# Two-layer graph attention: U combine moved next to the L combine, sign slots released by the L matmuls, heads of two batches in pairs, layer 1's projections over 14 slots

## The chip, the cores and the metric

The kernel runs on one core of one Trainium2 chip. The metric is device time in microseconds (us), lower is better. "PE" is TensorE, "PEld" its weight loads, "DVE" VectorE, "ACT" ScalarE, "POOL" GpSimd, "SP" SyncE.

## The reference

Two graph-attention layers, each followed by a residual and a layer norm, for 8 batches of 2048 nodes with 256 features and 4 heads of 64. Cut to what matters:

```python
f = (einsum('bni,oi->bno', x, W) + b).reshape(B, N, H, c)          # projection
s_src, s_dst = einsum('bnhc,hc->bnh', f, a_src), einsum('bnhc,hc->bnh', f, a_dst)
logits = leaky_relu(s_src[:, :, None] + s_dst[:, None, :], 0.2)    # [b, i, j, h]
probs = softmax(where(adj == 1, logits, -big), axis=2)
x = layernorm(x + einsum('bijh,bjhc->bihc', probs, f))             # layer 0
# layer 1: the same with its own W and a, and elu() on the sum before the residual
```

## The kernel before, in words

**The exponential is split by the sign of the logit.** The leaky relu has one slope where `s_src + s_dst` is positive and another where it is negative, so exp of it is a product of a factor of i and a factor of j on either side. For each pair of nodes only the sign and the adjacency are needed, as one bit each. A "unit" is one head of one layer of one batch: 8 x 2 x 4 = 64 units (list `UNIT`, L41 to L50). A unit has `J` = 8 "slots", each with 256 source nodes j, so there are 512 slots. In a slot:

- ACT makes two tiles of signs, `L8[slot % 4]`, from `sB` and `sd` (L468, two instructions), and may write a ring slot again when PE has ended both products of the slot four before (`pair_done`, L466).
- DVE masks them with the adjacency words `M`: `lower_mask` (L714) in place in `L8`, and `upper_mask` (L722) from `M` and `L8` into `G8`. DVE runs `lower_mask(slot)`, then `upper_mask(slot - 1)`, then the side jobs of that slot (L765 to L770). So the G mask of a slot stands behind the L mask of the next one.
- PE multiplies 64 blocks of `L8` with `V` into banks 0 to 2 ("L matmuls", then `l_used`), then 64 blocks of `G8` with `V` into banks 3 to 5 ("G matmuls", then `pair_done`), both on L361, and after them its side jobs of the slot.

Behind a unit DVE reads its sums: the **L combine** (L640, three instructions, `tt` = L sums x E) and the **U combine** (L644, three instructions, adds the sums of the G matmuls). The next unit's first L matmul waits for the L combine to read the bank (`l_free`), its first G matmul for the U combine (`u_free`). Then DVE divides (L653, L654), adds the residual (layer 0: L666; layer 1: elu with ACT's L421 and DVE's L672, L673), and behind the fourth head come the statistics (L678), ACT's reciprocal root (L429, L431) and the normalisation (layer 0 on DVE, L705; layer 1 on ACT, L437, 16 instructions).

**Side jobs stand in tables by slot,** one table for each engine, and each engine runs its own in order. A "stream" is the projection of one layer of one batch: 8 transposes T (PE L326, copied by ACT L404), 16 products P (PE L334, read by DVE L573 and L575), then S (the `s` values, for `sB`), a maximum, `exponents` on DVE (L586 to L589) and their exp on ACT (L416). M jobs transpose the next batch's adjacency (PE L347) and insert it in `M` (DVE L557); ahead of them DVE clears the old bit (L566). DVE takes a P or M job two slots behind PE (`LAG_DVE`), ACT a T or S job three slots behind (`LAG_ACT`). T, P, S and M share two banks in turn, so a job waits until the job two before it has been read.

```python
if l == 0:
    start, slots = (J * (n0 - 3), 14)
else:
    start, slots = J * (n0 - 2) + 3, 6
span(stream_jobs(s), start, slots, PE_JOBS)
last = start + slots - 1
```

Here `n0` is the unit at which the stream's layer begins. Units repeat in **rounds** of eight with the same jobs; position 0 is the first head of layer 0 of a new batch. Units 12 to 19, 20 to 27, 28 to 35, 36 to 43 and 44 to 51 are whole rounds; below, the round of units 36 to 43 and its neighbours stand for all. Heads of layer 0 of batch b+1 stand at positions 0, 2, 4, 5 and heads of layer 1 of batch b at 1, 3, 6, 7.

Of the kernel before, what the change touches and what calls it, by code (L numbers as in the profile page):

```python
# [21 lines left out]
def gat_kernel(nc, x, adj, w0, b0, a0, w1, a1_src, a1_dst, out):  # L22
    B, N, D = x.shape
# [6 lines left out]
    J = T // 2  # L30
    GROUPS = T // 2
    WORDS = N // 2
    RING = 4
# [7 lines left out]
    UNIT = [(0, 0, h) for h in range(H)]  # L41
    for it in range(B - 1):
        up, down = [(it + 1, 0, h) for h in range(H)], [(it, 1, h) for h in range(H)]
        if it == 0:
            UNIT += up[:3] + down[:2] + up[3:] + down[2:]
        elif it == B - 2:
            UNIT += up[:1] + down[:1] + up[1:] + down[1:]
        else:
            UNIT += [up[0], down[0], up[1], down[1], up[2], up[3], down[2], down[3]]
    UNIT += [(B - 1, 1, h) for h in range(H)]  # L50
    AT = {u: n for n, u in enumerate(UNIT)}
    UNITS = len(UNIT)
# [11 lines left out]
    def span(jobs, start, slots, table):  # L64
        for i, job in enumerate(jobs):
            table.setdefault(start + i * slots // len(jobs), []).append(job)

    PE_JOBS, DVE_JOBS, ACT_JOBS, POOL_JOBS, SP_JOBS = {}, {}, {}, {}, {}

    def put(table, slot, *job):  # L70
        table.setdefault(slot, []).append(job)
# [3 lines left out]
    def stream_jobs(s):  # L75
        jobs = [("T", s, 0)]
        for g in range(GROUPS):
            if g + 1 < GROUPS:
                jobs.append(("T", s, g + 1))
            jobs += [("P", s, 2 * g), ("P", s, 2 * g + 1)]  # L80
        return jobs

    for s, (b, l) in enumerate(STREAM):
        n0 = AT[b, l, 0]
        if s == 0:
            continue
        if l == 0:
            start, slots = (J * (n0 - 3), 14)
        else:
            start, slots = J * (n0 - 2) + 3, 6  # L90
        span(stream_jobs(s), start, slots, PE_JOBS)
        last = start + slots - 1
        put(PE_JOBS, last + 2, "S", s)
        put(DVE_JOBS, last + LAG_DVE, "max", s)
        put(POOL_JOBS, last + LAG_DVE, "max", s)
        put(DVE_JOBS, last + LAG_DVE + 2, "exponents", s)
        put(ACT_JOBS, last + LAG_DVE + 2, "exp", s)

    for b in range(1, B):
        n0 = AT[b, 0, 0]  # L100
        start = J * max(n0 - 8, 0)
# [11 lines left out]
    for n, (b, l, h) in enumerate(UNIT):  # L113
        at = J * (n + 1)
        put(DVE_JOBS, at + 1, "lower", n)
        put(DVE_JOBS, at + 2, "upper", n)
        put(DVE_JOBS, at + 3, "divide", n)
        if l == 0:
            put(DVE_JOBS, at + 4, "add", n)
        else:  # L120
            put(ACT_JOBS, at + 4, "elu", n)
            put(DVE_JOBS, at + 6, "elu", n)
        if n + 1 < UNITS:
            for i in range(6):
                put(DVE_JOBS, J * n + 5 + i // 2, "V", n + 1, i)
        if h == H - 1:
            first = at + 5 if l == 0 else at + 7
            for i in range(T):
                put(DVE_JOBS, first + i // 6, "stat", b, l, i)
            put(DVE_JOBS, first + 3, "var", b, l)  # L130
            put(ACT_JOBS, first + 4, "rsqrt", b, l)
            put(DVE_JOBS, first + 5, "norm", b, l)
            if l == 1:
                put(ACT_JOBS, first + 6, "norm", b)
# [14 lines left out]
    with ctx:  # L149
# [3 lines left out]
        def sem(name):  # L153
            return ctx.enter_context(nc.semaphore(name))
# [41 lines left out]
        s = {n: sem(n) for n in (  # L196
            "ident_ready w_dma wt_done wt_copied wa_done const_ready x0_dma x1_dma out0_dma out1_dma "
            "stage0_dma stage1_dma mask_transposed mask_ready x_transposed xT_ready tiles_normed projected "
            "f_ready pmax_ready dmax_ready s_transposed sT_ready rows0_dma rows1_dma sB0_dma sB1_dma "
            "expo_ready exp_ready v_ready z_ready l_ready g_ready l_used pair_done l_free u_free "  # L200
            "y_ready yexp_ready var_ready rsqrt_ready rs_ready norm_ready dve_step").split()}
# [24 lines left out]
        with nc.Block() as block:  # L226
# [62 lines left out]
            def _(pe):  # L289
# [22 lines left out]
                def prepare(job):  # L312
                    kind, bk = job[0], bank[BANK_OF[job]]
                    if BEFORE[job]:
                        done, count = consumer(BEFORE[job])
                        pe.wait_ge(done, count)
                    if kind == "T":
                        _, st, g = job
                        b, l = STREAM[st]
                        if l == 0:  # L320
# [8 lines left out]
                    elif kind == "P":  # L329
                        _, st, t = job  # L330
                        b, l = STREAM[st]
                        pe.wait_ge(s["xT_ready"], st * GROUPS + t // 2 + 1)
                        for c in range(K):
                            last = pe.matmul(bk[:, 0:EX], XT[:, t // 2 % 2, c, t % 2 * P:(t % 2 + 1) * P],  # L334
                                             Wx[:, l, c, :], start=c == 0, stop=c == K - 1)
                        last.then_inc(s["projected"], 1)
                    elif kind == "S":
                        st = job[1]
                        pe.wait_ge(s["f_ready"], st * T + T)
                        pe.transpose(bk[:, 0:P], sd[:, st % 4, :, :, :].rearrange("p q h t -> p (q h t)"),  # L340
                                     idf[:, :]).then_inc(s["s_transposed"], 1)
                    else:
                        _, b, t = job
                        c = b * GROUPS + t // 2
                        pe.wait_ge(stage_dma[c % 2], 16 * (c // 2 + 1))
                        for j in range(J):
                            last = pe.transpose(bk[:, j * P // 2:(j + 1) * P // 2].bitcast(F16),  # L347
                                                stage[:, c % 2, t % 2, j * 2 * P:(j + 1) * 2 * P].bitcast(F16),
                                                idh[:, :])
                        last.then_inc(s["mask_transposed"], 1)  # L350
# [41 lines left out]
            def _(act):  # L392
# [47 lines left out]
                def side_jobs(slot):  # L440
                    for job in ACT_JOBS.get(slot, []):
                        if job[0] == "T":
                            copy_xT(*job[1:])
                        elif job[0] == "S":
                            copy_sT(job[1])
                        elif job[0] == "exp":
                            factors(job[1])
                        elif job[0] == "elu":
                            elu(job[1])
                        elif job[0] == "rsqrt":  # L450
                            rsqrt(*job[1:])
                        elif job[0] == "norm":
                            normalise(job[1])
# [5 lines left out]
                for slot in range(SLOTS + 3 * J):  # L459
                    n, p = slot // J, slot % J  # L460
                    if n < UNITS:
                        b, l, h = UNIT[n]
                        if p == 0:
                            act.wait_ge(sB_dma[n % 2], 16 * (n // 2 + 1))
                        if slot >= RING:
                            act.wait_ge(s["pair_done"], slot - RING + 1)  # L466
                        for r in range(2):
                            last = act.activation(  # L468
                                L8[:, slot % RING, :].bitcast(I8).rearrange("p (i r) -> p i r", r=2)[:, :, r],
                                sB[:, n % 2, :], ACT.Sign, bias=sd[:, SID[b, l] % 4, 1, h, 2 * p + r:2 * p + r + 1])  # L470
                        last.then_inc(s["z_ready"], 1)
                    side_jobs(slot)
# [41 lines left out]
            def _(dve):  # L514
# [31 lines left out]
                def bit_word(b):  # L546
                    return SBITS[b % 3] * 0x01010101
# [170 lines left out]
                def upper_mask(slot):  # L718
                    b = UNIT[slot // J][0]
                    dve.wait_ge(s["l_ready"], slot + 1)  # L720
                    dve.wait_ge(s["mask_ready"], inserted[0])
                    dve.scalar_tensor_tensor(G8[:, slot % RING, :], M[:, slot % J, :], bit_word(b),  # L722
                                             L8[:, slot % RING, :], ALU.bitwise_and, ALU.bitwise_xor)\
                        .then_inc(s["g_ready"], 1)
                    uppered[0] += 1
# [66 lines left out]
```

## Time and profile before

| | us |
|---|---|
| median of 3 runs | 3047.29 (3034.59 to 3050.12) |
| profiled execution, its own time | 3046.39 |
| its span, first to last instruction | 3044.6 |
| PE busy, weight loads busy | 2552.2, 2462.6 |
| DVE busy, ACT busy | 2329.4, 2194.4 |

The mean granted TensorE clock was 0.944 of full speed. In the page, the chain of work that ended last is followed back from the last instruction; a group of instructions has its busy time, the mean time of one, and the idle time of its engine just before it with what ended that time.

### The profile page before, as it was taken

How to read it: one execution, taken by the hardware profiler on the slowest of the kernel's cores; microseconds unless marked ns; L12 is line 12 of the kernel's file. 1: busy time of each engine (PE TensorE's matmuls, PEld its weight loads, DVE VectorE, ACT ScalarE, POOL GpSimd, SP SyncE). 2: the span in 40 equal slices, each digit the busy share in tenths (PEclk: the TensorE clock that was granted, in tenths of full speed). 3: DMA queues.
4: the chain of work that ended last, by engine and by line, in shares of the span. 5: the costliest groups of instructions: out<-in, count | busy, mean ns of one | idle time of the engine just before them, and what ended most of it. 6: DMA issues, size and time to landing. Idle time of an engine off the chain costs nothing.

```text
span 3044.6 us, 143649 instructions
## 1 busy us (share of the span) xinstructions
PE 2552.2 (84%) x68140; PEld 2462.6 (81%) x68140; DVE 2329.4 (77%) x3350; ACT 2194.4 (72%) x1411; POOL 61.4 (2%) x92
## 2 busy tenths in 40 slices
PE   4698899887897879988799787897878988998985
PEld 3698788787897879977789787897778977897875
DVE  2577877777887788877787777887778778888875
ACT  1577678658786587866788657886678766997885
POOL 0000000000000000000000000000000000000000
PEclk9799999998999999999899898999989989999998
DMA  5732231004510044101440014400242000100110
GB/s 123 95 44 47 36 58 39 17 17 74 105 38 17 9 94 82 35 17 35 95 59 31 17 38 92 59 31 17 43 91 41 31 17 31 59 32 17 45 44 30
DMA packets 47420, 144.61 MB, mean 47 GB/s; under 512 B 4208, under 2 KB 5872, under 8 KB 38640
## 3 DMA queue, kind: packets, MB, share of 16 engines
q0 software_dynamic: 17408, 33.56, 12.4%
q1 hardware_dynamic: 29424, 101.86, 9.5%
q8 instruction: 535, 8.77, 1.2%
q14 instruction: 53, 0.43, 0.0%
HBM read 218.76 MB, written 17.30 MB: 78 GB/s over the span
## 4 chain that ended last, share of the span: by engine, by line
PE 42%; DVE 32%; ACT 12%; issue 12%; DMA 1%; SPq 0%; DVEq 0%; POOL 0%; ACTq 0%; POOLq 0%
PE bank L361 32%; DVE G L722 9%; ACT L L468 8%; PE bank L334 7%; DVE L L714 6%; DVE st L678 3%; ACT X L437 2%; DVE tt L640 2%; DVE V L613 2%; PE bank L347 1%; DVE M L557 1%; DVE X L705 1%; PE bank L326 1%; DVE X L673 1%; DVE tt L644 1%
## 5 line engine op out<-in xcount | busy, mean ns | idle before, releaser
L468 ACT ACTIVATE L<-sB,sd 128x2048 int8<-128x2048 f32 x1024 | 1981.9, 1995 | 288.0 <-PE bank L361 270.8
L361 PE MATMUL bank<-V,G 128*128 128x65 f16 x32768 | 1162.2, 197 | 277.6 <-DVE tt L644 128.8
L361 PEld LDWEIGHTS bank<-V,G 128*128 128x128 fp8e4 x32768 | 1108.0, 99 | 295.7 <-issue 169.1
L361 PE MATMUL bank<-V,L 128*128 128x65 f16 x32768 | 1142.1, 195 | 67.2 <-DVE tt L640 47.0
L361 PEld LDWEIGHTS bank<-V,L 128*128 128x128 fp8e4 x32768 | 1102.6, 99 | 89.8 <-issue 74.1
L714 DVE SCALAR_TENSOR_TENSOR L<-L,M 128x1024 int32<-128x1024 int32 x512 | 624.4, 1220 | 234.4 <-ACT L L468 229.5
L722 DVE SCALAR_TENSOR_TENSOR G<-M,L 128x1024 int32<-128x1024 int32 x512 | 623.7, 1218 | 0.0
L573 DVE TENSOR_TENSOR F<-bank,bx 128x256 f32<-128x256 f32 x256 | 108.1, 423 | 241.2 <-PE bank L334 241.0
L334 PE MATMUL bank<-Wx,XT 128*128 128x264 f32 x1024 | 270.5, 403 | 21.7 <-ACT XT L404 19.5
L404 ACT ACTIVATE XT<-bank 128x512 f32<-128x512 f32 x128 | 74.6, 595 | 255.8 <-PE bank L326 255.8
L334 PEld LDWEIGHTS bank<-Wx,XT 128*128 128x128 f32 x1024 | 182.9, 193 | 54.5 <-ACT XT L404 24.8
L557 DVE SCALAR_TENSOR_TENSOR M<-bank,M 128x512 int32<-128x512 int32 x112 | 77.5, 692 | 134.2 <-PE bank L347 129.2
L607 DVE TENSOR_TENSOR FE<-F,E 128x1040 f32<-128x1040 f32 x128 | 158.4, 1237 | 2.6 <-ACT E L416 0.4
L613 DVE TENSOR_TENSOR V<-FE,V 128x1040 f16<-128x1040 f32 x128 | 158.4, 1237 | 2.2
L347 PE MATMUL bank<-idh,stage 128*128 128x128 f16 x1024 | 86.3, 235 | 37.3 <-DMA stage<-in_adj_dram 27.7
L416 ACT ACTIVATE E<-Ein 128x192 f32<-128x192 f32 x16 | 5.8, 363 | 153.1 <-DVE Ein L589 153.1
L347 PEld LDWEIGHTS bank<-idh,stage 128*128 128x128 f16 x1024 | 68.9, 106 | 42.2 <-issue 30.6
L326 PE MATMUL bank<-idf,X 128*128 128x128 f32 x512 | 77.6, 280 | 29.7 <-DVE sd L575 28.5
L640 DVE TENSOR_TENSOR tt<-bank,E 128x455 f32<-128x455 f32 (+1 forms) x192 | 87.2, 510 | 6.2 <-PE bank L361 6.1
L610 DVE CAST V<-FE 128x1040 f16<-128x1040 f32 x128 | 89.5, 699 | 2.3
L326 PEld LDWEIGHTS bank<-idf,X 128*128 128x128 f32 x512 | 58.0, 142 | 39.8 <-DVE sd L575 33.9
L678 DVE BATCH_NORM_STATS2 st<-X 128x6 f32<-128x256 f32 x256 | 87.7, 411 | 0.0
(65 smaller groups left out, 701.8 us busy)
## 6 DMA issues: line engine op xcount, KB each, us to landing
sB<-s_rows SPq DMA_DIRECT2D x64, 1024.0 KB, 4.9
stage<-in_adj_dram POOLq DMA_DIRECT2D x64, 512.0 KB, 8.7
X<-in_x_dram SPq DMA_DIRECT2D x8, 2048.0 KB, 11.3
out_dram<-X SPq DMA_DIRECT2D x8, 2048.0 KB, 11.8
s_rows<-sT SPq DMA_DIRECT2D x16, 32.0 KB, 1.8
X<-in_L_gnn_W_dram SPq DMA_DIRECT2D x2, 128.0 KB, 2.3
Wx<-in_L_gnn_W_dram SPq DMA_DIRECT2D x2, 128.0 KB, 2.2
bx<-in_L_gnn_b_dram SPq DMA_DIRECT2D x1, 128.0 KB, 3.2
```

The source lines that it names most:

```text
L326: last = pe.transpose(bk[:, (c * 2 + t) * P:(c * 2 + t + 1) * P], X[:, b % 3, 2 * g + t, c * P:(c + 1) * P], idf[:, :])
L334: last = pe.matmul(bk[:, 0:EX], XT[:, t // 2 % 2, c, t % 2 * P:(t % 2 + 1) * P], Wx[:, l, c, :], start=c == 0, stop=c == K - 1)
L347: last = pe.transpose(bk[:, j * P // 2:(j + 1) * P // 2].bitcast(F16), stage[:, c % 2, t % 2, j * 2 * P:(j + 1) * 2 * P].bitcast(F16), idh ...
L361: last = pe.matmul(o, weights(buf, slot, i, r), V[:, n % 2, t, 2 * q + part, :], start=t == 0 and i % PER_BANK == 0 and part == 0, stop=t ...
L468: last = act.activation(L8[:, slot % RING, :].bitcast(I8).rearrange("p (i r) -> p i r", r=2)[:, :, r], sB[:, n % 2, :], ACT.Sign, bias=sd[ ...
L573: dve.tensor_tensor(F[:, fbuf(st), t, :, 0:C], pb[:, 0:D].rearrange("p (h c) -> p h c", h=H), bx[:, l, 0:D].rearrange("p (h c) -> p h c", ...
L607: v_step[n, i] = step(dve.tensor_tensor(FE[:, :, :], F[:, fbuf(st), :, h, :], e, ALU.mult))
L613: dve.tensor_tensor(lo, FE[:, :, :], hi, ALU.subtract).then_inc(s["v_ready"], 1)
L640: last = dve.tensor_tensor(o, bank[k][:, 0:m * CE].rearrange("p (i c) -> p i c", c=CE), e, ALU.mult)
L678: x_step[b, l, "stat"] = step(dve.bn_stats(st6[:, i, :], X[:, b % 3, i, :]))
L714: dve.scalar_tensor_tensor(z, z, bit_word(b), M[:, slot % J, :], ALU.bitwise_and, ALU.bitwise_and)\
L722: dve.scalar_tensor_tensor(G8[:, slot % RING, :], M[:, slot % J, :], bit_word(b), L8[:, slot % RING, :], ALU.bitwise_and, ALU.bitwise_xor)\
```

## The change

It has four parts.

1. The U combine is in the same DVE slot as the L combine and directly behind it (before: one slot later, behind one more L mask and G mask).
2. ACT's sign instruction waits for `l_used` and `g_ready` of the slot four before in place of `pair_done`: the ring slot of `L8` is free once the L matmuls and the G mask have read it. The ring slot of `G8` is now guarded by a wait of `upper_mask` for `pair_done` of the slot four before.
3. In a round, positions 1 and 2 change places: layer 0's heads at 0, 1, 4, 5 and layer 1's at 2, 3, 6, 7. The round of batch 7 is changed in the same way; the first is not.
4. Layer 1's stream is laid over 14 slots, from slot 3 of the third unit ahead (before: 6 slots, from slot 3 of the second unit ahead), for batches 1 to 6. Since layer 1 begins one unit later, the stream starts in the same place, slot 3 of position 7.

```diff
-            UNIT += up[:1] + down[:1] + up[1:] + down[1:]
+            UNIT += up[:2] + down[:1] + up[2:] + down[1:]
         else:
-            UNIT += [up[0], down[0], up[1], down[1], up[2], up[3], down[2], down[3]]
+            UNIT += [up[0], up[1], down[0], down[1], up[2], up[3], down[2], down[3]]
...
             start, slots = (J * (n0 - 3), 14)
+        elif b == 0 or b == B - 1:
+            start, slots = J * (n0 - 2) + 3, 6
         else:
-            start, slots = J * (n0 - 2) + 3, 6
+            start, slots = J * (n0 - 3) + 3, 14
...
         put(DVE_JOBS, at + 1, "lower", n)
-        put(DVE_JOBS, at + 2, "upper", n)
+        put(DVE_JOBS, at + 1, "upper", n)
         put(DVE_JOBS, at + 3, "divide", n)
...
                         if slot >= RING:
-                            act.wait_ge(s["pair_done"], slot - RING + 1)
+                            act.wait_ge(s["l_used"], slot - RING + 1)
+                            act.wait_ge(s["g_ready"], slot - RING + 1)
...
                     dve.wait_ge(s["mask_ready"], inserted[0])
+                    if slot >= RING:
+                        dve.wait_ge(s["pair_done"], slot - RING + 1)
                     dve.scalar_tensor_tensor(G8[:, slot % RING, :], M[:, slot % J, :], bit_word(b),
```

**DVE where unit 40 begins (slots 1 to 3), before.** `tt<-bank,E` is the L combine of unit 39, `tt<-bank,tt` its U combine, `L<-L,M` and `G<-M,L` are the masks.

```order
L714 SCALAR_TENSOR_TENSOR L<-L,M 128x1024 [waits mask_ready,z_ready]
L722 SCALAR_TENSOR_TENSOR G<-M,L 128x1024 [waits mask_ready,l_ready]
L640 TENSOR_TENSOR tt<-bank,E 128x455 [waits dve_step,l_used]
L640 TENSOR_TENSOR tt<-bank,E 128x455
L640 TENSOR_TENSOR tt<-bank,E 128x130
L714 SCALAR_TENSOR_TENSOR L<-L,M 128x1024 [waits mask_ready,z_ready]
L722 SCALAR_TENSOR_TENSOR G<-M,L 128x1024 [waits mask_ready,l_ready]
L644 TENSOR_TENSOR tt<-bank,tt 128x455 [waits l_free,pair_done]
L644 TENSOR_TENSOR tt<-bank,tt 128x455
L644 TENSOR_TENSOR tt<-bank,tt 128x130
```

The same place in the changed kernel, whose line numbers are 2 to 5 higher:

```order
L717 SCALAR_TENSOR_TENSOR L<-L,M 128x1024 [waits mask_ready,z_ready]
L727 SCALAR_TENSOR_TENSOR G<-M,L 128x1024 [waits pair_done,mask_ready,l_ready]
L643 TENSOR_TENSOR tt<-bank,E 128x455 [waits y_ready,l_used]
L643 TENSOR_TENSOR tt<-bank,E 128x455
L643 TENSOR_TENSOR tt<-bank,E 128x130
L647 TENSOR_TENSOR tt<-bank,tt 128x455 [waits l_free,pair_done]
L647 TENSOR_TENSOR tt<-bank,tt 128x455
L647 TENSOR_TENSOR tt<-bank,tt 128x130
L717 SCALAR_TENSOR_TENSOR L<-L,M 128x1024 [waits mask_ready,z_ready]
L727 SCALAR_TENSOR_TENSOR G<-M,L 128x1024 [waits pair_done,mask_ready,l_ready]
```

The three instructions of the U combine have moved ahead of one L mask and one G mask, and each G mask has one more wait.

**PE where layer 1's stream begins (position 7, slots 3 and 4), before.** `bank<-idf,X` is a T job, `bank<-Wx,XT` a P job.

```order
L361 MATMUL bank<-V,G 128x65 x63
L326 MATMUL bank<-idf,X 128x128 [waits tiles_normed,f_ready]
L326 MATMUL bank<-idf,X 128x128 x3
L326 MATMUL bank<-idf,X 128x128 [waits tiles_normed,sT_ready]
L326 MATMUL bank<-idf,X 128x128 x3
L334 MATMUL bank<-Wx,XT 128x264 [waits xT_ready]
L334 MATMUL bank<-Wx,XT 128x264
L334 MATMUL bank<-Wx,XT 128x264 [waits xT_ready]
L334 MATMUL bank<-Wx,XT 128x264
L361 MATMUL bank<-V,L 128x65 [waits l_ready]
```

And of the changed kernel:

```order
L363 MATMUL bank<-V,G 128x65 x63
L328 MATMUL bank<-idf,X 128x128 [waits tiles_normed,f_ready]
L328 MATMUL bank<-idf,X 128x128 x3
L328 MATMUL bank<-idf,X 128x128 [waits tiles_normed,sT_ready]
L328 MATMUL bank<-idf,X 128x128 x3
L363 MATMUL bank<-V,L 128x65 [waits l_ready]
L363 MATMUL bank<-V,L 128x65 x63
L363 MATMUL bank<-V,G 128x65 [waits g_ready]
L363 MATMUL bank<-V,G 128x65 x63
L336 MATMUL bank<-Wx,XT 128x264 [waits xT_ready]
L336 MATMUL bank<-Wx,XT 128x264
```

The first two products now stand behind the matmuls of one more slot, not directly behind the transposes whose copies they need.

**ACT at position 1 (slots 3 to 6) of the changed kernel.** `lnv<-ve` and `rs<-lnv` are the reciprocal root, `E<-Ein` is the exp of layer 1's stream, `X<-X,nt,rs` layer 1's normalisation.

```order
L431 ACTIVATE lnv<-ve 128x16 [waits var_ready]
L433 ACT_TABLE_LOAD
L433 ACTIVATE rs<-lnv 128x16 [waits rsqrt_ready]
L471 ACTIVATE L<-sB,sd 128x2048 [waits g_ready,l_used]
L471 ACTIVATE L<-sB,sd 128x2048
L418 ACTIVATE E<-Ein 128x192 [waits expo_ready]
L471 ACTIVATE L<-sB,sd 128x2048 [waits g_ready,l_used]
L471 ACTIVATE L<-sB,sd 128x2048
L413 ACTIVATE sT<-bank 64x128 [waits rows1_dma,s_transposed]
L439 ACTIVATE X<-X,nt,rs 128x256 [waits rs_ready]
L439 ACTIVATE X<-X,nt,rs 128x256 x15
L471 ACTIVATE L<-sB,sd 128x2048 [waits g_ready,l_used]
```

Before, the exp and the copy `sT` stood one unit earlier, at slots 4 and 5 of position 0, with the elu's exp behind the first:

```order
L468 ACTIVATE L<-sB,sd 128x2048 [waits pair_done]
L468 ACTIVATE L<-sB,sd 128x2048
L416 ACTIVATE E<-Ein 128x192 [waits expo_ready]
L421 ACTIVATE ye<-y 128x1024 [waits y_ready]
L468 ACTIVATE L<-sB,sd 128x2048 [waits pair_done]
L468 ACTIVATE L<-sB,sd 128x2048
L411 ACTIVATE sT<-bank 64x128 [waits rows1_dma,s_transposed]
```

The exp of layer 1's stream has moved to one slot ahead of the normalisation.

## Rows read from the trace of the kernel before

**Rows 1.** The page: busy time of each engine; chain that ended last, by engine

```profile
PE 2552.2 (84%) x68140; PEld 2462.6 (81%) x68140; DVE 2329.4 (77%) x3350; ACT 2194.4 (72%) x1411; POOL 61.4 (2%) x92
PE 42%; DVE 32%; ACT 12%; issue 12%; DMA 1%; SPq 0%; DVEq 0%; POOL 0%; ACTq 0%; POOLq 0%
```

**Rows 2.** Waits, whole span: us in total, times, longest

```profile
PE bank L361 <- DVE tt L644: 128.8, 55, 9.3
PE bank L361 <- DVE G L722: 117.2, 64, 6.0
PE bank L361 <- DVE tt L640: 47.0, 31, 3.5
```

**Rows 3.** Timeline, unit 40: start, us, what, idle before and its releaser

```profile
1965.50 1.36 DVE L640 TENSOR_TENSOR tt<-bank,E 128x455 f32<-128x455 f32 x3
1969.05 1.36 DVE L644 TENSOR_TENSOR tt<-bank,tt 128x455 f32<-128x455 f32 x3
1969.81 2.18 PE L361 MATMUL bank<-V,G 128*128 128x65 f16 x64 [1.36 <-DVE tt L644]
1972.04 3.90 ACT L468 ACTIVATE L<-sB,sd 128x2048 int8<-128x2048 f32 x2 [2.96 <-PE bank L361]
1976.79 19.14 ACT L468 ACTIVATE L<-sB,sd 128x2048 int8<-128x2048 f32 x10
1977.85 2.15 PE L361 MATMUL bank<-V,G 128*128 128x65 f16 x64
1981.84 2.16 PE L361 MATMUL bank<-V,G 128*128 128x65 f16 x64
```

**Rows 4.** Windows, units 36, 37, 40, all 36 to 43: length, busy of PE, PEld, DVE, ACT, POOL; clock, DMA, GB/s

```profile
1783.40:1834.50 51.10, 41.26 (x1076) 40.06 (x1074) 39.33 (x60) 36.06 (x22) 2.77 (x3) 0.93 0.36 65
1834.50:1883.70 49.20, 38.62 (x1055) 37.90 (x1056) 36.00 (x54) 38.02 (x35) 1.43 (x2) 0.86 0.39 80
1966.30:2001.40 35.10, 32.84 (x1024) 32.28 (x1024) 30.68 (x33) 31.21 (x18) 0.00 (x0) 1.00 0.19 42
sum 375.60, PE 318.13 PEld 307.47 DVE 292.32 ACT 274.06 POOL 7.43; mean PE 39.77 PEld 38.43 DVE 36.54 ACT 34.26 POOL 0.93
```

**Rows 5.** Timeline, unit 35 (position 7), slots 0 to 2

```profile
1716.33 0.36 ACT L416 ACTIVATE E<-Ein 128x192 f32<-128x192 f32 x1 [11.62 <-DVE Ein L589]
1719.65 3.88 ACT L468 ACTIVATE L<-sB,sd 128x2048 int8<-128x2048 f32 x2
1723.57 1.23 DVE L714 SCALAR_TENSOR_TENSOR L<-L,M 128x1024 int32<-128x1024 int32 x1 [7.27 <-ACT L L468]
1726.62 3.42 PE L361 MATMUL bank<-V,G 128*128 128x65 f16 x64 [7.83 <-DVE tt L644]
1735.88 2.16 PE L361 MATMUL bank<-V,G 128*128 128x65 f16 x64
```

**Rows 6.** Windows: layer 1's stream (6 slots), a layer 0 stream (14 slots)

```profile
1738.00:1793.00 55.00, 46.62 (x876) 41.92 (x873) 38.23 (x67) 34.93 (x24) 0.00 (x0) 0.94 0.01 2
2001.40:2079.00 77.60, 75.15 (x1893) 71.77 (x1894) 59.41 (x95) 58.49 (x37) 0.00 (x0) 1.00 0.05 17
```

**Rows 7.** Timeline, unit 36 (position 0): clear of M; exp of layer 1's stream

```profile
1773.87 4.90 DVE L566 TENSOR_SCALAR M<-M 128x1024 int32<-128x1024 int32 x8
1803.06 0.36 ACT L416 ACTIVATE E<-Ein 128x192 f32<-128x192 f32 x1 [10.10 <-DVE Ein L589]
1810.61 3.06 PE L361 MATMUL bank<-V,G 128*128 128x65 f16 x64 [2.90 <-DVE G L722]
```

**Rows 8.** Timeline, unit 37 (position 1): reciprocal root, normalisation, PE behind it

```profile
1844.92 0.22 ACT L429 ACTIVATE lnv<-ve 128x16 f32<-128x16 f32 x1 [8.71 <-DVE ve L690]
1846.57 7.67 ACT L468 ACTIVATE L<-sB,sd 128x2048 int8<-128x2048 f32 x4
1854.63 7.98 ACT L437 ACTIVATE X<-X,nt,rs 128x256 f32<-128x256 f32 x16 [0.39 <-DVE nt L700]
1868.85 3.70 PE L361 MATMUL bank<-V,G 128*128 128x65 f16 x64 [5.86 <-DVE G L722]
```

## Prediction

> **What bounds the kernel now.** I read the busy times first, then the waits, then one round by windows, then the places in the timeline where PE stands still. PE is busy for 84% of the span, DVE 77%, ACT 72%, and the chain that ended last runs 42% over PE, 32% over DVE and 12% over ACT [rows 1]. So no engine bounds the whole. A look at a quiet unit shows why. From one slot's G matmuls to the next slot's lie 1981.84 - 1977.85 = 3.99 us; five slots of signs take ACT 19.14 us, 3.83 each [rows 3]. In unit 40 PE is busy 32.8 us, DVE 30.7, ACT 31.2, of 35.1 [rows 4]. Three engines need nearly the same time. Then each burst of side jobs on one of them empties the ring, and it fills again by only 0.16 us (3.99 - 3.83) a slot, until PE has side jobs of its own.
>
> A round takes 375.6 us with PE busy for 318.1 [rows 4]: 57 us in which PE stands. The waits name where. PE waits 128.8 us for the U combine, 117.2 for the G mask and 47.0 for the L combine [rows 2]. (The rest lies before side jobs, or is matmuls at the lower clock, which count as busy.)
>
> **Part 1, the U combine, has a price that can be read.** In unit 40 DVE's L combine starts at 1965.50 and the U combine at 1969.05; two masks lie between. PE has finished the L matmuls by then and waits 1.36 us [rows 3]. When the U combine follows directly it starts at 1965.50 + 1.36 = 1966.86 and ends at 1968.2; PE wants the first G matmul at 1969.81 - 1.36 = 1968.45 and finds its bank read. So the 1.36 goes. What it costs: the L mask and G mask of the next slots come 1.36 us later, but PE wants that G mask only a whole slot (3.99 us) later, so the L and G matmuls of the first slot cover it. If DVE is early, the U combine waits for the last G matmuls and holds the masks behind it. The wait can be no longer than the G matmuls less the L combine, 2.16 - 1.36 = 0.8 us, and is hidden likewise.
>
> How many such waits are there? Of the 128.8 us in 55 waits, six stand at position 7 and are of another kind: 7.8 us in unit 35 [rows 5], and the longest is 9.3 [rows 2]. I put the six at about 54 us, which leaves 75 us in 49 waits. At position 7 I count nothing. There ACT waits 11.62 us for DVE's exponents, its next signs begin at 1719.65, DVE idles 7.27 us for them, and only behind them come two masks, the U combine (PE waits 7.83) and the layer norm; PE's G matmuls of slot 2 then start at 1735.88 [rows 5]. With the U combine ahead, the exponents come 1.36 us later (they now stand behind both combines), so signs and masks come 1.36 later, and the U combine's own 1.36 is missing behind them. The layer norm starts when it did, and 1735.88 stays. PE does its matmuls sooner and waits at another place. Of the 75 I take **60 us**: some of those waits hide a late mask that then comes to the front.
>
> **Part 2, the ring,** gives ACT its slot one set of G matmuls earlier: 2.0 us, or 3.4 where these wait. In unit 40 ACT waits 2.96 us for PE directly behind the late G matmuls [rows 3]. The gain lies where ACT waited for PE and PE a little later for a mask. Nearest rows: PE's 117.2 us for the G mask above, zero below, since in streams ACT's copies of T stay three slots behind PE and hold it there anyway. The new wait of the G mask costs nothing: the L mask ahead of it on DVE needs signs which needed the L matmuls of a slot later than the one waited for. I take **15 us**, nearer to zero, because most of the 117.2 stands behind bursts longer than 2 us (5.86 behind the normalisation [rows 8]).
>
> **Part 4, the stream.** Six slots of layer 1's stream take 55.0 us, layer 0's fourteen 77.6, with the same 8 T and 16 P [rows 6]. Bare slots would be 6 x 3.99 = 24.0 and 14 x 3.99 = 55.9, so a stream costs 31.0 us packed and 21.7 spread, and the spread one runs with PE busy for 97% at a clock of 1.00 against 85% at 0.94. If layer 1's spread costs the same, each gives back 9.3 us; six streams (batches 1 to 6), 56 us. Against it: the stream now lies over position 0 too, with the clear of M (4.90 us, [rows 7]) and the M jobs. Three slots get a P or T and an M that waits for the first job of the same slot to be read. PE side jobs make slots of 5.6 us there, which cover more of DVE's bursts than 4.0 did; but the clear stands ahead of the L combine and I expect PE to wait 3 to 5 us for that once a round. Then the exp moves from position 0 to position 1, next to the normalisation. In position 0 its wait of 10.10 us cost PE 2.90 and some more at the next slots [rows 7]; in position 1 ACT already waits 8.71 us and normalises for 7.98, with PE idle 5.86 [rows 8], and a second wait there costs ACT about 4 us: the first of two pairs of signs from 1846.57 ended near 1850.4, and DVE's side jobs of that slot, among which the exponents will be, ended just ahead of 1854.63 [rows 8]. I set these two against each other. Sum of part 4: 56 less 6 for the clear, **50 us**, bounds 10 and 90.
>
> **Part 3, the order,** moves one elu (2 DVE instructions, 1 ACT) from position 2 to 3 and makes room for the longer stream. The work is the same; I count 0.
>
> Sum: 60 + 15 + 50 = 125. The profiled execution took 3046.4, 0.9 below the median: 3047.3 - 125 = **2922 us**.
>
> **The clock** needs a word, because a wait can cost twice. In unit 40, with its wait of 1.36 us, the granted clock stays at 1.00; in unit 37, with 5.86, it is 0.86 on average, so the lower level (1.2 GHz) is granted for part of it [rows 4, 8]. So I count no clock gain for part 1; in part 4 it is in the 9.3. The Trainium skill, "TensorE: Matmul & The Clock Gate", section "Loop structure matters more than you think", says that VectorE's reading of the results does not cool the array while a wait of 8 us does. The trace agrees on both. Were each microsecond of wait worth the same share of the clock loss, part 1 would return some 20 us more (2900).
>
> **Rivals.** (a) *Engines of equal rate swallow it*, 20%. ACT needs 3.83 us a slot and DVE 30.7 us in a unit of 35.1; PE saved from a 1.36 us wait meets a sign that is late. It speaks for this that 32% of the chain is DVE. Against: in units like 40 both have 4 us of room. Then part 1 gives 20, part 4 30: 2997, range 2970 to 3025. (b) *Slower*, 8%: *ACT's lead goes at position 1.* The wait for exponents (10.10 now) stands whole beside the 7.98 of the normalisation with one pair of signs between, 18 us in which ACT does 3.8 us of signs, and PE loses 12 us more than now in each of six rounds, and units behind it start without lead so that part 1 gives only 20. Sum: -20 - 30 + 72 + what ring refill costs in the next units, 5 x 6 = 30: 3047 + 52 = 3099. It decides from about 9 us a round on. Against it: DVE's exponents come when PE ends slot 2, and ACT reaches that point late already. (c) *More than forecast*, 14%: the removed waits also end the PE idle at the last slots of each unit, and the ring takes 50 of the 117.2; 60 + 50 + 75 = 185: 2862. The forecast itself, 2880 to 2970: 58%.
>
> **Numbers.** The range that leaves out 2 in 10 goes from 2865 to 3015. Differences under 0.5% (15 us) can't be told from none here. Faster: forecast, (c) and nearly all of (a): 0.86; same 0.06; slower 0.08.
>
> **What would show it.** PE's wait for the U combine should fall from 128.8 to under 70, with waits for the G mask at position 7 instead; ACT's wait for PE falls; the stretch of position 7 behind slot 3 shrinks from 45 us (1738.0 to 1783.4 [rows 4, 6]) to about 33, position 0 stays near 51; the exp at position 1 waits 3 to 5 us. A unit like 40 should take 33.5. Wrong if position 1 grows by over 9 us, or if units like 40 keep 35.

## The result and the profile after

The changed kernel took 2930.11 us (2927.7 to 2931.07, 4 runs) against 3047.06 us before, a ratio of 0.9625 with a 95% interval of 0.9609 to 0.9641: 3.75% or 114 us faster. (The ratio is worked out from all runs; the two medians alone differ by 117 us. All gains below go by ratios.) I had forecast 2922, with a range of 2865 to 3015. The profiled execution of after took 2927.7 us.

The work is the same, as the page of after shows; the busy times are those of before within 20 us, and the span around them is 119 us shorter [rows 1]:

```profile
span 2925.9 us, 144094 instructions
PE 2535.7 (87%) x68140; PEld 2451.1 (84%) x68140; DVE 2328.9 (80%) x3350; ACT 2179.8 (74%) x1411; POOL 55.4 (2%) x92
```

The waits of after (us in total, times, longest). L363 is the old L361, L643 the L combine, L647 the U combine, L717 and L727 the L and G mask, L471 the signs:

```profile
PE bank L363 <- DVE G L727: 168.9, 79, 7.4
PE bank L363 <- DVE tt L643: 61.6, 40, 4.3
ACT L L471 <- PE bank L363: 110.0, 77, 27.6
ACT XT L406 <- PE bank L328: 249.8, 93, 8.8
ACT E L418 <- DVE Ein L592: 141.5, 16, 15.1
ACT ye L423 <- DVE y L657: 103.8, 30, 14.7
ACT lnv L431 <- DVE ve L693: 79.3, 10, 9.2
```

The waits of ACT before, which the rows ahead of the prediction don't show:

```profile
ACT L L468 <- PE bank L361: 270.8, 193, 30.5
ACT E L416 <- DVE Ein L589: 153.1, 16, 11.6
ACT lnv L429 <- DVE ve L690: 66.6, 10, 9.2
ACT ye L421 <- DVE y L654: 44.6, 14, 14.7
```

PE's wait for the U combine, 128.8 us before [rows 2], has no row any more. The wait for the G mask rose by 52 us (117.2 to 168.9) and the one for the L combine by 15 (47.0 to 61.6). The runs with single parts say which part is behind each: with the U combine's move alone (e1) the G mask has 171.3 and the L combine 48.5; with order and stream alone (e4) the L combine has 59.4. So the 52 come with the U combine's move, and most of the 15 with order and stream. ACT waits 161 us less for PE with its signs; its three waits for DVE grew by 60 us together (264.3 to 324.6).

The windows of after, for the units that answer to [rows 4] (36, 37, 40, and a round's sum):

```profile
1708.10:1759.60 51.50, 47.95 (x1112) 44.93 (x1113) 41.50 (x67) 34.90 (x22) 1.43 (x2) 0.95 0.24 23
1759.60:1811.40 51.80, 40.87 (x1061) 40.20 (x1062) 38.11 (x64) 38.93 (x37) 1.79 (x3) 0.87 0.43 98
1891.20:1924.80 33.60, 32.50 (x1025) 32.12 (x1024) 30.68 (x33) 31.43 (x18) 0.00 (x0) 1.00 0.23 48
2013.00:2068.60 55.60, 43.00 (x1062) 41.37 (x1063) 44.06 (x73) 44.60 (x31) 0.00 (x0) 0.90 0.11 41
sum 360.50, PE 320.56 PEld 310.31 DVE 292.62 ACT 272.04 POOL 6.43; mean PE 40.07 PEld 38.79 DVE 36.58 ACT 34.00 POOL 0.80
```

Position 0 is as long as it was and now holds most of the stream (PE 47.95 us busy, 41.26 before). Position 7 (unit 43, the fourth row) takes 55.6 us. Unit 40 takes 33.6 in place of 35.1, with the clock at 1.00 both times.

The timeline at the start of unit 40, after, answers to [rows 3]:

```profile
1890.39 1.36 DVE L643 TENSOR_TENSOR tt<-bank,E 128x455 f32<-128x455 f32 x3
1891.85 1.37 DVE L647 TENSOR_TENSOR tt<-bank,tt 128x455 f32<-128x455 f32 x3
1893.18 2.15 PE L363 MATMUL bank<-V,G 128*128 128x65 f16 x64
1893.38 3.90 ACT L471 ACTIVATE L<-sB,sd 128x2048 int8<-128x2048 f32 x2 [0.23 <-PE bank L363]
```

The U combine starts 1.46 us behind the L combine (3.55 before), PE's first G matmul has no idle time in brackets, and ACT waits 0.23 us where it waited 2.96.

### The profile page after: what moved, and what is told of

It reads as the page before. It is cut to its first block and busy times, and to the rows that moved or that the text cites. A ratio compares the mean times of both kernels' runs of the same rounds, so it can differ in the third digit from the quotient of the medians.

```text
span 2925.9 us, 144094 instructions
## 1 busy us (share of the span) xinstructions
PE 2535.7 (87%) x68140; PEld 2451.1 (84%) x68140; DVE 2328.9 (80%) x3350; ACT 2179.8 (74%) x1411; POOL 55.4 (2%) x92
## 3 DMA queue, kind: packets, MB, share of 16 engines
q0 software_dynamic: 17408, 33.56, 12.8%
## 5 line engine op out<-in xcount | busy, mean ns | idle before, releaser
L471 ACT ACTIVATE L<-sB,sd 128x2048 int8<-128x2048 f32 x1024 | 1969.0, 1994 | 131.3 <-PE bank L363 110.0
L363 PE MATMUL bank<-V,G 128*128 128x65 f16 x32768 | 1156.4, 196 | 200.1 <-DVE G L727 168.9
L363 PEld LDWEIGHTS bank<-V,G 128*128 128x128 fp8e4 x32768 | 1101.8, 99 | 214.5 <-DVE G L727 178.7
L363 PE MATMUL bank<-V,L 128*128 128x65 f16 x32768 | 1142.8, 196 | 85.3 <-DVE tt L643 61.6
L363 PEld LDWEIGHTS bank<-V,L 128*128 128x128 fp8e4 x32768 | 1104.1, 99 | 114.7 <-issue 95.5
L717 DVE SCALAR_TENSOR_TENSOR L<-L,M 128x1024 int32<-128x1024 int32 x512 | 624.3, 1220 | 194.6 <-ACT L L471 189.3
L727 DVE SCALAR_TENSOR_TENSOR G<-M,L 128x1024 int32<-128x1024 int32 x512 | 623.9, 1219 | 0.0
L406 ACT ACTIVATE XT<-bank 128x512 f32<-128x512 f32 x128 | 74.4, 593 | 249.8 <-PE bank L328 249.8
L349 PE MATMUL bank<-idh,stage 128*128 128x128 f16 x1024 | 85.4, 233 | 38.7 <-DMA stage<-in_adj_dram 27.0
L418 ACT ACTIVATE E<-Ein 128x192 f32<-128x192 f32 x16 | 5.8, 363 | 141.5 <-DVE Ein L592 141.5
L423 ACT ACTIVATE ye<-y 128x1024 f32<-128x1024 f32 x32 | 33.8, 1057 | 103.8 <-DVE y L657 103.8
L643 DVE TENSOR_TENSOR tt<-bank,E 128x455 f32<-128x455 f32 (+1 forms) x192 | 87.2, 510 | 12.7 <-PE bank L363 12.7
L647 DVE TENSOR_TENSOR tt<-bank,tt 128x455 f32<-128x455 f32 (+1 forms) x192 | 87.7, 513 | 11.3 <-PE bank L363 5.3
## 6 DMA issues: line engine op xcount, KB each, us to landing
out_dram<-X SPq DMA_DIRECT2D x8, 2048.0 KB, 12.3
```

The source lines that it names most:

```text
L363: last = pe.matmul(o, weights(buf, slot, i, r), V[:, n % 2, t, 2 * q + part, :], start=t == 0 and i % PER_BANK == 0 and part == 0, stop=t ...
L471: last = act.activation(L8[:, slot % RING, :].bitcast(I8).rearrange("p (i r) -> p i r", r=2)[:, :, r], sB[:, n % 2, :], ACT.Sign, bias=sd[ ...
L647: last = dve.tensor_tensor(o, bank[U0 + k][:, 0:m * CE].rearrange("p (i c) -> p i c", c=CE), o, ALU.add)
L717: dve.scalar_tensor_tensor(z, z, bit_word(b), M[:, slot % J, :], ALU.bitwise_and, ALU.bitwise_and)\
```

## Where the time went, by position

To compare kernels I took from each trace the time from a unit's first L matmul to the next unit's, and the mean over the five whole rounds (units 12 to 51). Times of slots below are taken in the same way, from one slot's first L matmul to the next slot's. The columns are the positions of a round; letters are the parts: U the U combine, R the ring, O the order of heads, S the spread stream. "Gain" is (1 - ratio) x 3047 us for the whole run; by the intervals it is good to 3 to 8 us, and a difference of two gains to 5 to 10. Two things to keep in mind: in the rows with O, positions 1 and 2 hold each other's heads, and the packed stream stands in its old place (from slot 3 of position 7) in e7, but one unit later in e8.

| kernel | 0 | 1 | 2 | 3 | 4 | 5 | 6 | 7 | round | gain |
|---|---|---|---|---|---|---|---|---|---|---|
| before | 51.0 | 48.5 | 42.9 | 37.3 | 35.2 | 43.8 | 47.2 | 67.0 | 372.8 | |
| e1: U | 51.2 | 46.2 | 44.0 | 35.9 | 34.2 | 42.2 | 45.9 | 68.7 | 368.4 | 46 |
| e2: R | 50.8 | 49.2 | 42.6 | 37.4 | 34.1 | 43.3 | 47.2 | 66.9 | 371.5 | 14 |
| e3: U R | 51.0 | 45.8 | 43.2 | 35.8 | 34.2 | 42.3 | 45.9 | 68.7 | 367.0 | 58 |
| e8: O | 57.3 | 55.0 | 41.2 | 39.6 | 35.2 | 43.8 | 47.1 | 51.6 | 370.8 | 7 |
| e4: O S | 52.0 | 55.5 | 40.8 | 39.5 | 35.2 | 43.8 | 47.2 | 53.9 | 367.8 | 19 |
| e5: R O S | 52.2 | 55.0 | 40.7 | 39.5 | 34.0 | 43.5 | 47.2 | 53.6 | 365.7 | 47 |
| e6: U O S | 51.4 | 50.4 | 41.2 | 39.3 | 33.7 | 42.2 | 45.9 | 53.3 | 357.4 | 115 |
| e7: U R O | 51.1 | 45.7 | 41.0 | 39.0 | 33.7 | 42.4 | 45.9 | 69.0 | 367.7 | 58 |
| after: U R O S | 51.5 | 51.0 | 40.1 | 38.7 | 33.7 | 42.4 | 45.9 | 53.6 | 356.8 | 114 |
| e9: + exp late | 51.9 | 47.4 | 41.7 | 38.7 | 33.7 | 42.4 | 45.9 | 46.8 | 348.5 | 183 |
| e10: + norm in parts | 51.4 | 44.5 | 39.9 | 40.7 | 33.7 | 42.4 | 45.9 | 53.8 | 352.3 | 148 |
| e11: both | 51.6 | 40.5 | 40.7 | 41.0 | 33.7 | 42.3 | 45.9 | 46.3 | 341.9 | 215 |
| e12: and clear late | 55.0 | 40.5 | 39.9 | 40.4 | 33.7 | 42.4 | 45.9 | 43.3 | 341.1 | 220 |

A round became 16.0 us shorter: 13.4 at position 7, 2.8 at 2, 1.3 to 1.5 at each of 4, 5 and 6, and 2.5 and 1.4 given back at positions 1 and 3. The first 12 units became 30.5 us shorter, the last 12 8.1.

## The experiments

My theory was the sum as it stands on record: U 60, R 15, S 50 and O 0 us, adding up. The rival was that the parts need each other.

**e1: the U combine alone.**

```diff
-        put(DVE_JOBS, at + 2, "upper", n)
+        put(DVE_JOBS, at + 1, "upper", n)
```

> The kernel before with part 1 alone. My sum: 60 us less, about 2987, PE's wait for the U combine (128.8 us) gone but for what reappears as waits for the G mask at position 7, units like 40 at 33.7 in place of 35.2. Rival (engines of equal rate swallow it): with the shorter ring ACT is late instead, 20 us less, about 3027, and units like 40 stay near 35.

Measured: 2995.19 us, ratio 0.9848 (0.9827 to 0.9868), 46 us. The wait for the U combine went as said. The windows of unit 35 (position 7) before, then of units 35 and 40 of this kernel, and under them its wait for the G mask:

```profile
1715.10:1783.40 68.30, 52.09 (x1104) 47.99 (x1105) 48.45 (x91) 42.71 (x32) 0.00 (x0) 0.89 0.05 18
1692.30:1762.70 70.40, 55.35 (x1104) 51.15 (x1105) 50.31 (x94) 42.60 (x32) 0.00 (x0) 0.86 0.05 18
1941.50:1975.10 33.60, 32.34 (x1024) 32.09 (x1024) 30.77 (x33) 31.00 (x18) 0.00 (x0) 1.00 0.19 44
```

```profile
PE bank L361 <- DVE G L722: 171.3, 74, 7.4
```

Unit 40 is as short as in after, so ACT's rate swallows nothing there: the rival of equal rates fails in the quiet units. What I had missed is position 7, which grew by 1.7 us on average (unit 35: from 68.3 to 70.4, the clock from 0.89 to 0.86), and position 2, by 1.1. Of the 1.7, 1.3 lie in the last slot of position 7 (9.5 to 10.8 us), where the packed stream still runs. There a T job of PE waits until DVE has read a product (`sd`), and DVE's read stands behind the clear, two masks and the L combine; now it stands behind the U combine as well. Before, then e1:

```profile
1782.91 0.65 PE L326 MATMUL bank<-idf,X 128*128 128x128 f32 x4 [3.18 <-DVE sd L575]
```

```profile
1761.81 1.12 PE L326 MATMUL bank<-idf,X 128*128 128x128 f32 x4 [4.66 <-DVE sd L575]
```

The wait is 1.48 us longer, about the time of the U combine (1.37 us). Why position 2 grew stays open.

**e2: the ring alone**, the two waits of ACT and DVE as in the change's diff.

> The kernel before with part 2 alone (sign slots released by the L matmuls). My sum: 15 us less, about 3032, most of it in the last two slots of units like 40. Rival (parts need each other): with the U combine still late ACT's earlier start covers a late G matmul, and the ring gives 30 us or more; or nothing, since streams hold ACT three slots behind PE.

Measured: 3027.58 us, ratio 0.9954 (0.9939 to 0.9969), 14 us. The size is that of my sum, and at position 4 the place too: 1.1 of the 1.3 us a round, in the last two slots (unit 40: from 4.6 and 5.1 to 4.3 and 4.0). By the traces, though, the five rounds give only 6.5 us, and the first and the last 12 units 12.3.

**e3: U combine and ring.**

> Parts 1 and 2 together, old order and packed stream. Additive by my sum: 75 us less, about 2972. Rival: less than the larger of the two alone plus 10, if both remove the same wait.

Measured: 2983.32 us, ratio 0.9809 (0.9792 to 0.9827), 58 us. Additive with e1 and e2 (46 + 14), 17 short of my sum, 14 of them in the U combine.

**e4: order and stream alone**, with the other two parts as before.

> Parts 3 and 4 alone. My sum: 50 us less, about 2997, with position 7 some 11 us shorter and positions 0 and 1 as before. Rival: the stream's gain needs the deeper ring, since M jobs in the same slots wait for ACT's copies: 20 us less, about 3027.

Measured: 3021.38 us, ratio 0.9938 (0.992 to 0.9957), 19 us. Position 7 gave 13.1 us a round, more than I said, but position 1 took back 7.0. My 50 us for these two parts was wrong where they stand alone, and the rival had the size (20 us); whether it had the reason is asked next. The parts alone come to 46 + 14 + 19 = 79 us, and together they are 114. The next two runs ask which parts help each other.

**e5: the changed kernel without the U combine's move, and e6: without the ring.**

```diff
# e5, against the changed kernel
-        put(DVE_JOBS, at + 1, "upper", n)
+        put(DVE_JOBS, at + 2, "upper", n)
# e6, against the changed kernel
-                            act.wait_ge(s["l_used"], slot - RING + 1)
-                            act.wait_ge(s["g_ready"], slot - RING + 1)
+                            act.wait_ge(s["pair_done"], slot - RING + 1)
...
-                    if slot >= RING:
-                        dve.wait_ge(s["pair_done"], slot - RING + 1)
```

> The changed kernel with the U combine back in its own slot (parts 2, 3 and 4). The parts alone gave 46, 14 and 19 us, 79 in sum, together 114: some pair is worth more than its parts. If that pair is the U combine and the spread stream (alone, the moved U combine made position 7 1.7 us a round longer ahead of the packed stream), this takes 75 us more than the changed kernel, about 3005. If it is ring and stream, 46 more, about 2976.

> The changed kernel with the sign slots released by the whole slot again (parts 1, 3 and 4). Theory U combine and stream: 14 us more than the changed kernel, about 2944. Rival, ring and stream (ACT reaches the copies of the spread stream too late with the short ring): 45 us more, about 2975, with the streams' slots at positions 7 and 0 longer.

Measured: e5 2998.85 us, ratio 0.9846 (0.983 to 0.9862); e6 2930.58 us, ratio 0.9624 (0.9609 to 0.964). So the U combine is worth 67 us in the changed kernel, 46 alone; the ring is worth nothing in the changed kernel (0.9624 against 0.9625), 14 alone and 28 where only the order and the stream stand beside it (e4 to e5). So the rival of e4 had a part of the reason: the ring is worth some 14 us more beside order and stream. The larger pair is the U combine with order and stream: 46 and 19 alone, 115 together (e6), 50 us over their sum. Without the U combine's move position 1 (unit 37) takes 56.3 us against 51.8 in after:

```profile
1802.50:1858.80 56.30, 41.58 (x1060) 40.77 (x1061) 38.41 (x65) 38.36 (x36) 1.79 (x3) 0.85 0.41 91
```

Against e1, the U combine gives 4.0 us at position 1 where it gave 2.3, 0.6 at position 2 where it cost 1.1, and costs nothing at position 7; these three make up the difference. At two of them the trace shows the chain. At position 7 the last slot takes 8.9 us in e5 and in after: no T job waits there for DVE's read, as it did in e1. At position 1 the late U combine costs more beside the spread stream. DVE reads two of the stream's products between the L and the U combine there, and PE waits twice as long for it. Before, then e5:

```profile
1839.33 3.38 PE L361 MATMUL bank<-V,G 128*128 128x65 f16 x64 [1.79 <-DVE tt L644]
```

```profile
1808.19 3.44 PE L363 MATMUL bank<-V,G 128*128 128x65 f16 x64 [3.47 <-DVE tt L647]
```

So in slot 0 of position 1 the move gives 2.5 us in the old order (8.4 to 5.9, before to e1) and 5.0 in the new (11.0 to 6.0, e5 to after). Position 2 has no such reading.

Why does the ring give nothing? The waits of e6, with the short ring, to be read beside those of after:

```profile
ACT XT L406 <- PE bank L328: 216.3, 92, 8.9
ACT L L470 <- PE bank L363: 204.4, 155, 30.6
PE bank L363 <- DVE G L724: 174.2, 83, 7.5
ACT E L418 <- DVE Ein L591: 127.5, 16, 13.1
ACT ye L423 <- DVE y L656: 73.9, 20, 14.7
ACT lnv L431 <- DVE ve L692: 61.8, 10, 7.7
```

With the deeper ring ACT waits 94 us less for PE before its signs, but 61 more for DVE (E 14, ye 30, lnv 18) and 34 more for PE's transposes (XT, 216.3 to 249.8): together 95. PE's wait for the G mask falls by 5 us only. ACT runs ahead and then stands at its next side job, whose input comes later. Most of the lead is lost there, before it can cover a burst. This says why the ring is worth little, not why it is worth 14 us in one kernel and 0 in another: alone (e2) it moves ACT's waits in the same way, 157 us less for PE, and 126 more at the same four side jobs. The step from 14 to 0 stays open, and a part of it may be noise.

**e7: the changed kernel with a packed stream** in the old place. The exponents, the exp and the copy for `sB` follow the stream's last slot and so are back at position 0.

```diff
         else:
-            start, slots = J * (n0 - 3) + 3, 14
+            start, slots = J * (n0 - 3) + 3, 6
```

> The changed kernel with layer 1's stream packed into 6 slots from the same slot on (parts 1 to 3); its exponents and exp are back at position 0. By my sum 50 us more than the changed kernel, about 2980, as parts 1 and 2 alone, with position 7 at 68 and position 1 back at 46. Rival (the order of heads has a worth of its own): 2965 or less.

Measured: 2987.78 us, ratio 0.9809 (0.9794 to 0.9825). Spreading is worth 56 us, where I had 50, and the order of heads, with the stream in its old place, nothing beside parts 1 and 2 (e3 has the same ratio). The two windows are the 14 slots from the stream's first and the seven slots behind them (unit 37 from slot 1), first in after, then in e7:

```profile
1676.50:1766.50 90.00, 81.63 (x1933) 77.03 (x1930) 76.87 (x119) 63.89 (x41) 1.43 (x2) 0.94 0.18 26
1766.50:1811.40 44.90, 33.99 (x925) 33.52 (x923) 31.53 (x49) 38.93 (x37) 1.79 (x3) 0.89 0.49 113
```

```profile
1701.50:1805.60 104.10, 85.30 (x1935) 80.16 (x1932) 78.42 (x125) 64.68 (x43) 2.77 (x3) 0.92 0.18 33
1805.60:1846.00 40.40, 32.58 (x924) 32.00 (x922) 30.07 (x41) 38.06 (x35) 1.43 (x2) 0.92 0.46 97
```

The stream's stretch is 14.1 us shorter and the stretch behind it 4.5 longer, 9.6 net; six streams make 58. The clear costs PE what I took: 4.3 us at the start of position 0 (row under e12).

**e8: the order alone.** The packed stream is counted from layer 1's first head, so it begins one unit later with it.

> The kernel before with part 3 alone; the packed stream then stands at positions 0 and 1 (from slot 3 of position 0), since it is counted from layer 1's first head. My sum counts the order at 0. Since the packed stream now meets the M jobs, the second exp and the normalisation: 10 to 30 us more than before, about 3060. Rival (a stream behind the layer norm's stall is what hurts, and away from it position 7 shortens by more): 3020.

Measured: 3038.12 us, ratio 0.9978 (0.9968 to 0.9988), 7 us faster. My sign was wrong: positions 0 and 1 grew, by 12.8 us a round, but position 7 shrank by 15.4, since the stream has left it. The rival had the direction, not the size (3020).

**Why position 1 is long, and position 7 still.** The timeline of after at position 1 (unit 37), ACT and then PE:

```profile
1777.97 0.36 ACT L418 ACTIVATE E<-Ein 128x192 f32<-128x192 f32 x1 [3.85 <-DVE Ein L592]
1782.18 7.96 ACT L439 ACTIVATE X<-X,nt,rs 128x256 f32<-128x256 f32 x16
...
1784.57 3.62 PE L363 MATMUL bank<-V,G 128*128 128x65 f16 x64 [3.29 <-DVE G L727]
1796.39 3.70 PE L363 MATMUL bank<-V,G 128*128 128x65 f16 x64 [5.71 <-DVE G L727]
```

And at position 7 (unit 35), which answers to [rows 5]:

```profile
1656.53 0.36 ACT L418 ACTIVATE E<-Ein 128x192 f32<-128x192 f32 x1 [15.10 <-DVE Ein L592]
1659.86 3.88 ACT L471 ACTIVATE L<-sB,sd 128x2048 int8<-128x2048 f32 x2
1663.77 1.23 DVE L717 SCALAR_TENSOR_TENSOR L<-L,M 128x1024 int32<-128x1024 int32 x1 [7.27 <-ACT L L471]
1666.19 3.70 PE L363 MATMUL bank<-V,G 128*128 128x65 f16 x64 [6.17 <-DVE G L727]
1674.48 2.17 PE L363 MATMUL bank<-V,G 128*128 128x65 f16 x64 [1.58 <-DVE G L727]
```

ACT stands 15.1 us for exponents that DVE makes in the same slot, and nobody needs their exp before `V` is made four slots later. The last runs take this wait and the burst of normalisation away.

```diff
# e9, e11, e12: exp later on ACT
-        put(ACT_JOBS, last + LAG_DVE + 2, "exp", s)
+        put(ACT_JOBS, last + LAG_DVE + (5 if l == 0 else 3), "exp", s)
# e10, e11, e12: layer 1's root and norm 2 slots later, the normalisation in four parts
-            put(ACT_JOBS, first + 4, "rsqrt", b, l)
-            put(DVE_JOBS, first + 5, "norm", b, l)
+            put(ACT_JOBS, first + 4 + 2 * l, "rsqrt", b, l)
+            put(DVE_JOBS, first + 5 + 2 * l, "norm", b, l)
             if l == 1:
-                put(ACT_JOBS, first + 6, "norm", b)
+                for part in range(4):
+                    put(ACT_JOBS, first + 8 + 2 * part, "norm", b, part)
...
# e12: the clear one slot later, behind the combines
-            put(DVE_JOBS, start, "clear", b)
+            put(DVE_JOBS, start + 1, "clear", b)
```

> The changed kernel with ACT's exp of a stream 3 slots later for layer 0 and 1 slot later for layer 1, so that ACT does not stand for DVE's exponents of the same slot (15.10 us at position 7, and a wait at position 1 that I hold for the reason why position 1 grew from 45.8 to 51.0 us). Expected: position 7 at 45 in place of 53.6, position 1 at 47, about 60 us less than the changed kernel, 2870. Rival: ACT's reciprocal root waits in the same slot anyway and the layer norm on DVE sets position 7: 20 us less, from position 1 alone.

> The changed kernel with layer 1's reciprocal root 2 slots later and its normalisation in four parts of four instructions over eight slots. The 7.98 us burst and the wait for the variance are then inside the ring's cover: position 1 falls from 51.0 to about 43, position 2 by 1: about 50 us less, 2880. Rival: the normalisation only delays signs that were late anyway because of the exponents: 15 us less.

> Both. Additive: about 100 us less than the changed kernel, 2830. Rival (they share position 1): 75 less.

> Both, and the clear of M one slot later, behind the combines: slot 0 of position 0 takes 8.3 us where its work is 6.0, which I put to the clear ahead of the L combine. 2 to 3 us a round, 10 to 15 us less than the run without it. Rival: a clear later delays the G mask of the next slot by as much, no difference.

Measured: e9 2862.07 us, ratio 0.94 (0.9378 to 0.9423), 69 us less than after by the ratios. Its window of position 7 (unit 35):

```profile
1626.70:1673.60 46.90, 40.89 (x1061) 39.29 (x1061) 43.77 (x73) 40.17 (x27) 0.00 (x0) 0.94 0.15 48
```

And the layer norm and the exp in its timeline:

```profile
1632.43 5.26 DVE L708 TENSOR_SCALAR X<-X,mean,rs 128x256 f32<-128x256 f32 x16
1636.92 0.35 ACT L418 ACTIVATE E<-Ein 128x192 f32<-128x192 f32 x1
```

The exp has no wait left here (in the whole run ACT's wait for exponents falls from 141.5 to 4.8 us), and the layer norm starts 5.8 us behind the unit's start (1626.67) where it started 13.1 us behind it in after (1653.83 and 1666.88): it was the wait for the exponents that held signs, masks and layer norm. The rival's wait for the reciprocal root is real, from 79.3 to 125.6 us, but it takes back only a part.

e10: 2899.64 us, ratio 0.9514 (0.9489 to 0.9539), 34 us less, where I said 50. Position 1 fell to 44.5 (I said 43), but position 3 grew by 2.0, though the four parts end in slot 5 of position 2; why stays open. e11: 2829.17 us, ratio 0.9293 (0.9272 to 0.9314), 101 less than after against 69 + 34: additive. e12: 2825.4 us, ratio 0.9278 (0.9259 to 0.9297), which can't be told from e11. The table shows what the later clear did: position 0 grew by 3.4 us and position 7 shrank by 3.0. By slots, in the round of units 36 to 43, the last slot of position 7 fell from 9.8 to 5.4 us, and the first two of position 0 rose from 8.6 and 5.0 to 10.2 and 6.4. PE where unit 36 begins in e11, then DVE's clear and PE in e12:

```profile
1656.79 3.68 PE L364 MATMUL bank<-V,L 128*128 128x65 f16 x64 [4.32 <-DVE tt L645]
```

```profile
1645.02 4.90 DVE L571 TENSOR_SCALAR M<-M 128x1024 int32<-128x1024 int32 x8
1652.79 0.67 PE L350 MATMUL bank<-idh,stage 128*128 128x128 f16 x8 [4.13 <-DVE sd L580]
```

In e11 PE waits 4.32 us for the L combine, which stands behind the clear, as I had it in the prediction; the wait ends with the first L matmul of unit 36 and so is counted to the last slot of position 7. In e12 this wait is gone. But the clear now stands ahead of DVE's read of a product (`sd`), and an M job of PE, which needs that product's bank, waits 4.13 us for it. The rival had the result; the way is another than it named, the read and not the G mask. The windows of e12, units 35 and 36:

```profile
1599.70:1643.10 43.40, 39.91 (x1061) 38.64 (x1062) 39.52 (x66) 36.60 (x26) 0.00 (x0) 0.96 0.16 52
1643.10:1698.00 54.90, 47.37 (x1115) 44.36 (x1114) 45.97 (x74) 37.29 (x23) 1.43 (x2) 0.97 0.23 22
```

e9 to e12 all beat both kernels; e11 and e12 are the fastest, by 7.1 and 7.2% against before.

## Why the prediction was right, point by point

- **The total.** The sum forecast a gain of 125 us, the ratio gives 114. Its terms were less right than their sum: taken out of the changed kernel one by one (e6, e5, e7), the ring was worth nothing, the U combine and the stream a little more than I took (67 and 56). And they do not simply add, as I took them to: put into the kernel before one by one they come to 79 us. That the whole landed near 125 is in part luck.
- **The U combine, 60 us.** The mechanism was right to the row: the 1.36 us at unit 40 are gone, and unit 40 took 33.6 us (I said 33.5). The term measured 46 alone and 67 in company, so 60 lies between, by luck as much as by count: my discount was for late masks in general, where e1 lost time at positions 7 and 2 of the packed kernel, most of it at a read of DVE that the combine delays. I said "under 70" for what would be left of the wait of 128.8; nothing was left under that name.
- **Position 7 counted at nothing** was right up to slot 2, as far as I had followed it; with the packed stream its last slot grew (e1). From the unit's start to the G matmuls of slot 2 before: 1735.88 - 1715.11 = 20.8 us (1715.11 is the start of its L matmuls) [rows 5]; after: 1674.48 - 1653.83 = 20.65. The wait moved there from the U combine (7.83 us) to the G mask (6.17 + 1.58), as forecast. ACT's wait for exponents rose from 11.62 to 15.10 with its earlier start, since it ends with DVE.
- **The ring, 15 us**, failed as a term: 14 alone, 0 in the changed kernel (e6). I had named streams as what holds ACT, and they do (34 of the 95 us); the side jobs that wait for DVE hold it more (61).
- **The stream, 50 us**, was right with 56 (e7), beside the other parts. Without the U combine's move and the ring it was not: order and stream gave 19 (e4), because two of the stream's reads come ahead of the late U combine. The estimate from layer 0's stream gave 9.3 us a stream, e7 to after 9.6 in one round. The stretch behind slot 3 of position 7 took 1708.1 - 1676.5 = 31.6 us (I said 33), position 0 51.5 (51).
- **"I set these two against each other"** was a weak step that came out well: the 14 slots of the stream gained 14.1 us, 4.8 more than my 9.3, and the stretch behind them lost 4.5 (e7 to after). The exp at position 1 waited 3.85 us (I said about 4) and position 1 grew by 5.3 us (e7 to after); in return position 0 took up 6.7 us more PE work in the same time.
- **The order, 0**: 0 beside parts 1 and 2 (e3 and e7). The 7 of e8 are the order together with a packed stream one unit later.
- **The clock.** Unit 40 stays at 1.00 before and after, so part 1 returned no clock there. The Trainium skill, "TensorE: Matmul & The Clock Gate", section "Loop structure matters more than you think", has it that VectorE's copying of a result does not cool the array; unit 40 agrees, with its 1.36 us of wait before. Where the move left longer waits the clock fell: position 7 of e1 (unit 35) ran at 0.86, before at 0.89.
- **The rivals.** (a) fails in the quiet units (e1's unit 40). (b), ACT's lead lost at position 1, was a true mechanism with a price of about 5 us a round, under the 9 from which it would have decided. (c) had the last slots of units shorten: position 4 went from 35.2 to 33.7, but its last slot still takes 5.1 us in unit 16, as before, and the ring took nothing.

## What to carry to other kernels

When three engines have nearly equal work, read which wait is *behind* the one removed before pricing it: here 54 of the 128.8 us removed came back as waits for the G mask (e1), and a deeper ring gave little since its user then stood at side jobs that wait for other engines. Read also what stands *between* two jobs of an in-order engine: a late combine costs more once a neighbour puts its reads ahead of it (position 1), and an early one delays the reads behind it (position 7). An instruction whose input another engine makes in the same slot belongs as late as its reader allows; moving ACT's exp, 0.36 us long, by three slots and by one gave 69 us. Splitting the 7.96 us burst of normalisation, with its root two slots later, gave 34. Spread a block of side work where the engine that runs it would otherwise be the short one.

## What I had not expected

Two parts were worth more together than apart: the U combine's move with order and stream 115 us (e6), alone 46 and 19. And moving the clear of M, which did hold PE for 4.3 us at the start of position 0, gave nothing that can be told from noise: the wait came back as 4.1 us at another job.
